# A low part of x behind those of the gelu output, eps added by single columns, and one more tile finished on ScalarE and GpSimd

**Profile.** One profiled execution on the slowest core, in us unless ns is written; L12 is line 12 of the kernel. 1 busy time (PEld: TensorE's weight loads), 2 busy tenths in 40 slices (PEclk: granted clock), 3 DMA queues, 4 the chain that ended last, 5 costly groups with the idle time before them and its releaser, 6 DMA issues. The chain is left out here.

```text
span 64.3 us, 916 instructions
## 1 busy us (share of the span) xinstructions
PE 55.3 (86%) x254; PEld 44.5 (69%) x254; DVE 51.7 (80%) x101; ACT 33.5 (52%) x53; POOL 44.1 (69%) x52
## 2 busy tenths in 40 slices
PE   0999999995999999999999999999999999980000
PEld 0979835873888888887888888788998889640000
DVE  0039999999099999979999997999999999999400
ACT  0070033969993019999910799990169772604000
POOL 5600007099879989998999899899988083493700
PEclk9999999999999999999999999999999999999975
DMA  0899999998999999999999999561001605244090
GB/s 0 265 386 194 297 301 387 384 431 347 410 448 416 405 418 410 418 443 386 409 410 413 420 441 403 224 278 79 0 10 48 283 0 217 110 163 163 0 331 0
DMA packets 5058, 17.92 MB, mean 279 GB/s; under 512 B 694, under 2 KB 694, under 8 KB 4668
## 3 DMA queue, kind: packets, MB, share of 16 engines
q1 hardware_dynamic: 4608, 16.80, 66.8%
q10 hardware_dynamic: 444, 1.06, 4.7%
HBM read 13.66 MB, written 4.19 MB: 278 GB/s over the span
## 5 line engine op out<-in xcount | busy, mean ns | idle before, releaser
L273 POOL TENSOR_TENSOR x_lo<-x_raw,x_hi 128x512 fp32r<-128x512 f32 x10 | 12.8, 1299 | 0.8 <-ACT x_hi L355 0.8
L709 PE MATMUL y_ps<-wu_hi,hid_lo 128*128 128x512 f32 x32 | 12.1, 400 | 0.7 <-DVE hid_lo L466 0.7
L676 PE MATMUL y_ps<-wu_hi,hid_hi 128*128 128x512 f32 x32 | 12.5, 395 | 0.0
L683 PE MATMUL y_ps<-wu_lo,hid_hi 128*128 128x512 f32 x32 | 12.2, 390 | 0.0
L284 POOL TENSOR_TENSOR wu_lo<-w_raw,wu_hi 128x512 fp32r<-128x512 f32 x8 | 10.9, 1361 | 1.7 <-ACT wu_hi L365 1.7
L477 DVE BATCH_NORM_STATS2 stats<-y_ps 128x6 f32<-128x512 f32 x16 | 10.5, 686 | 1.8 <-PE y_ps L683 1.8
L494 DVE SCALAR_TENSOR_TENSOR y_ps<-y_ps,mean_var,ln_gb 128x512 f32<-128x512 f32 x16 | 11.4, 748 | 0.0
L504 DVE SCALAR_TENSOR_TENSOR result<-y_ps,rstd,ln_gb 128x512 f32<-128x512 f32 x13 | 9.4, 739 | 0.1
L377 ACT ACTIVATE hid_hi<-hid_ps,w_raw 128x512 fp32r<-128x512 f32 x6 | 4.1, 688 | 9.3 <-PE hid_ps L637 8.2
L289 POOL TENSOR_TENSOR rstd<-var_eps,minus_half 128x2 f32<-128x2 f32 (+1 forms) x10 | 6.4, 640 | 2.7 <-DVE var_eps L485 2.7
L629 PE MATMUL hid_ps<-x_hi,wd_hi 128*128 128x512 f32 x20 | 8.2, 409 | 0.0
(11 more groups left out here) (51 smaller groups left out, 103.0 us busy)
## 6 DMA issues: line engine op xcount, KB each, us to landing
x_raw<-x_cols SPq DMA_DIRECT2D x6, 512.0 KB, 8.9
x_raw<-x_rows SPq DMA_DIRECT2D x3, 1024.0 KB, 10.8
out<-result SPq DMA_DIRECT2D x6, 512.0 KB, 4.7
w_raw<-weights SPq DMA_DIRECT2D x4, 512.0 KB, 9.4
ln_gb<-ln_rows SPq DMA_DIRECT2D x4, 512.0 KB, 13.4
w_raw<-weights SPq DMA_DIRECT2D x3, 516.0 KB, 11.6
x_raw<-x_cols ACTq DMA_DIRECT2D x2, 512.0 KB, 3.8
out<-result SPq DMA_DIRECT2D x4, 256.0 KB, 2.3
```

The costliest lines, as they stand in the source:

```text
L273: nc.gpsimd.tensor_tensor(x_lo[:, b % 2, k, :], x_raw[:, b, k, :], x_hi[:, b % 2, k, :].bitcast(F32), ALU.subtract).then_inc(x_lo_done, 1)
L676: nc.tensor.matmul(y_ps[:, t, :], hid_hi[:, p, j, t * P:(t + 1) * P], wu_hi[:, p, j, :], start=False, stop=False, skip_group_check=True)
L683: product = nc.tensor.matmul(y_ps[:, t, :], hid_hi[:, p, j, t * P:(t + 1) * P], wu_lo[:, p, j, :], start=False, stop=last, skip_group_chec ...
L709: product = nc.tensor.matmul(y_ps[:, t, :], hid_lo[:, p, j, t * P:(t + 1) * P], wu_hi[:, p, j, :], start=False, stop=last, skip_group_chec ...
```

**Starting point.**

- median of three runs: 66.01 us
- lowest and highest: 65.88 and 66.51 us
- the profiled execution: 66.02 us
- its span, first to last instruction: 64.3 us
- mean granted TensorE clock: 0.981 of full speed
- busy: TensorE products: 55.3 us (86% of the span)
- busy: VectorE: 51.7 us (80%)
- busy: GpSimd: 44.1 us (69%)
- busy: ScalarE: 33.5 us (52%)

**Reference program.**

```python
h = einsum('bsh,bhk->bsk', x, Wd[stream]) + bd      # 512 -> 256
h = gelu(h, approximate=False)
h = einsum('bsk,bkh->bsh', h, Wu[stream]) + bu      # 256 -> 512
h = x + h
mean, var = mean(h), mean((h - mean)**2)            # over the 512 features
h = (h - mean) * rsqrt(var + 1e-5) * g + b
```

**Change tried.** Three things are changed:

1. `split_x` is divided into `round_x` and `lo_x`. On VectorE the low part of batch 1's second chunk moves from before the two `hid_lo` of batch 0 to behind them.
2. `shift_var` takes one tile. Where one instruction added eps to the variances of two tiles (two columns), two instructions now add it to one column each.
3. Batch 2's tile 2 joins `SHARED`: VectorE no longer does its `finish`, ScalarE does a `scale` and GpSimd a `shift` for it, each just before that of tile 3. The numbers of the tiles behind it in `SHARED` rise by one. Two waits for `norm_done` follow: the store of batch 2's tiles 2 and 3 waits for `shifted` alone, and ScalarE's `copy_rows(3, 2)` waits for the `scale` of batch 2's tile 2.

```diff
--- before.py
+++ after.py
@@ -175,7 +175,7 @@
             return x_raw[:, b - 1, :, :].rearrange("q k s -> q (k s)").rearrange("q (t h) -> q t h", h=H)
 
 
-        SHARED = [(LAST - 1, 3), (LAST, 1), (LAST, 2)]
+        SHARED = [(LAST - 1, 2), (LAST - 1, 3), (LAST, 1), (LAST, 2)]
         LAST_ON_DVE = [0, 3]
 
         block = ctx.enter_context(nc.Block())
@@ -217,7 +217,7 @@
                 for c in range(2):
                     ts = slice(2 * c, 2 * c + 2)
                     if (b, 2 * c + 1) in SHARED:
-                        sp.wait_ge(norm_done, TT * b + 2 * c + 1)
+
                         sp.wait_ge(shifted, SHARED.index((b, 2 * c + 1)) + 1)
                     else:
                         sp.wait_ge(norm_done, TT * b + 2 * c + 2)
@@ -337,6 +337,7 @@
 
                     lo_wu(b + 1, 0)
                     inverse_std(b, 2, TT)
+            shift(LAST - 1, 2)
             shift(LAST - 1, 3)
             inverse_std(LAST, 0, 1)
             inverse_std(LAST, 1, 2)
@@ -443,6 +444,7 @@
             copy_rows(LAST, 0)
             copy_rows(LAST, 1)
             gelu_half(1, 0)
+            scale(LAST - 1, 2)
             scale(LAST - 1, 3)
             copy_rows(LAST, 2)
             copy_rows(LAST, 3)
@@ -452,11 +454,13 @@
 
         @block.vector
         def _(dve):
-            def split_x(b, k):
-                p, n = b % 2, KT * b + k + 1
+            def round_x(b, k):
                 dve.wait_ge(x_in[b][k // HALF], DMA)
-                nc.vector.tensor_copy(x_hi[:, p, k, :], x_raw[:, b, k, :]).then_inc(early_x_hi_done, 1)
-                dve.wait_ge(early_x_hi_done, n)
+                nc.vector.tensor_copy(x_hi[:, b % 2, k, :], x_raw[:, b, k, :]).then_inc(early_x_hi_done, 1)
+
+            def lo_x(b, k):
+                p = b % 2
+                dve.wait_ge(early_x_hi_done, KT * b + k + 1)
                 nc.vector.tensor_tensor(x_lo[:, p, k, :], x_raw[:, b, k, :], x_hi[:, p, k, :].bitcast(F32),
                                         ALU.subtract).then_inc(early_x_lo_done, 1)
 
@@ -480,10 +484,10 @@
                 dve.wait_ge(stats_done, TT * b + t + 1)
                 nc.vector.bn_aggr(mean_var[:, b % 2, t, :], stats[:, b % 2, t, :]).then_inc(mean_done, 1)
 
-            def shift_var(b, t0, t1):
-                dve.wait_ge(mean_done, TT * b + t1)
-                nc.vector.tensor_scalar(var_eps[:, b % 2, t0:t1], mean_var[:, b % 2, t0:t1, 1], EPS, None,
-                                        ALU.add).then_inc(var_done, t1 - t0)
+            def shift_var(b, t):
+                dve.wait_ge(mean_done, TT * b + t + 1)
+                nc.vector.tensor_scalar(var_eps[:, b % 2, t:t + 1], mean_var[:, b % 2, t, 1:2], EPS, None,
+                                        ALU.add).then_inc(var_done, 1)
 
             def centre(b, t):
 
@@ -533,26 +537,31 @@
                                             ALU.add).then_inc(sums_done, 1)
 
             for k in range(KT):
-                split_x(0, k)
+                round_x(0, k)
+                lo_x(0, k)
             choose_rows()
             split_bias()
-            split_x(1, 0)
-            split_x(1, 1)
+            round_x(1, 0)
+            lo_x(1, 0)
+            round_x(1, 1)
             for j in range(JT):
                 lo_hidden(0, j)
+            lo_x(1, 1)
             for b in range(LAST):
                 tile_stats(b, 0)
                 tile_stats(b, 1)
                 moments(b, 0)
                 moments(b, 1)
-                shift_var(b, 0, 2)
+                shift_var(b, 0)
+                shift_var(b, 1)
                 centre(b, 0)
                 centre(b, 1)
                 tile_stats(b, 2)
                 tile_stats(b, 3)
                 moments(b, 2)
                 moments(b, 3)
-                shift_var(b, 2, 4)
+                shift_var(b, 2)
+                shift_var(b, 3)
                 finish(b, 0)
                 finish(b, 1)
                 if b + 1 < LAST:
@@ -562,7 +571,8 @@
                     lo_hidden_half(0, 1)
                 centre(b, 2)
                 centre(b, 3)
-                finish(b, 2)
+                if (b, 2) not in SHARED:
+                    finish(b, 2)
                 if b + 1 < LAST:
                     lo_hidden(b + 1, 1)
                 else:
@@ -572,7 +582,7 @@
             for t in range(TT):
                 tile_stats(LAST, t)
                 moments(LAST, t)
-                shift_var(LAST, t, t + 1)
+                shift_var(LAST, t)
                 centre(LAST, t)
                 if t == 1:
                     lo_hidden_half(1, 1)
```

**Estimate beforehand.** TensorE was taken to set the pace of the middle, GpSimd 0.4 us per batch behind. A 0.93 us stall less 0.02 and 0.05 leaves 0.86, the other parts 0: 66.02 - 0.86 = 65.16 us, range 64.8 to 65.72.

**Outcome.** Change in run time: -1.3%.

The changed kernel has a median of 64.94 us (six runs, 64.73 to 66.59), the kernel before in the same comparison 65.87 us (six runs, 65.55 to 66.51). The ratio is 0.987, with a 95% interval of 0.9825 to 0.9911: 0.87 us faster, with an interval from 0.59 to 1.15. The difference of the two medians is 0.93. Ratios leave out runs over 1.5% above the fastest of their kernel, and in the second and third sets of the experiments, where the kernel before has times from 64.99 to 66.98 us, that takes out about half of its runs, so that the ratios there lie above what the medians say. The forecast was 65.16 us and 0.86 us. The profiled execution took 64.73 us with a span of 63.0 us (before 66.02 and 64.3).

The account below looks back on a forecast made before the run.

Parts of the forecast that it names:

- L683's product: Sign near 15 us: no TensorE idle there, and L683 at about 15.1.
- the load behind wd_lo: Sign in batch 1's second half: TensorE's weight load, wanted at 21.70, goes near 21.87 with a small stall.
- the last hid_lo: Sign near the end: hid_lo of the last quarter goes at 54.2 on VectorE, released by ScalarE.
- The stall is worth 0.93: Near 15 us: TensorE's load for the first hid_lo goes at 14.40 instead of 15.45, removing a 0.93 us stall.
- hid_lo runs undisturbed beside wu_lo: Batch 0, from about 13.35: GpSimd does not slow hid_lo; the second one's load goes at about 15.91, costing 0.02.
- The moved pass holds GpSimd's x_lo, and ScalarE covers it: Near 16 us: x_lo slips from 16.20 to 16.5; nothing lost, as wd_lo waits for ScalarE until 18.02.
- wd_lo is next, 0.05: Batch 1's second half: wd_lo ends at 21.83, making TensorE's load 0.17 late, costing 0.05 and leaving 0.86.
- Part 2 off the path: Single-column eps saves VectorE 0.9 us in each of three batches, becomes idle before hid_lo, costed at 0 on time.
- Part 3 at no cost and no gain: Batch 2's tile 2 off VectorE: cost 0, bounds 0 and +0.3; no gain, as last hid_lo waits for the gelu.
- the covers of 1.0 us: Near 50 to 54 us: ScalarE's copies and batch 3's tile 0 rstd are each ready 1.0 us before needed.
- Rival (b): VectorE's saving counts at the end: 0.86 + 0.9 + 0.65 = 2.4 us off, 63.6; partly, 64.3. Chance 0.07.

Follow-up runs that it names:

- only_order: Kernel before with only the low part of batch 1's second x chunk moved behind the two hid_lo: 65.17 us against 66.04, ratio 0.990.
- gpsimd_waits: Kernel before, VectorE's order kept, GpSimd's first wu_lo waits for the low part of batch 1's second chunk: 65.36 us against 66.00, ratio 0.998.
- after_again: The changed kernel run once more, in the second set, beside the kernel before: 65.21 us against 65.94, ratio 0.996.
- gpsimd_spare: Changed kernel with a spare 0.53 us GpSimd fill in batches 0 to 2, ahead of the second wd_lo: 66.28 us, kernel before 66.00, ratio 1.013.
- no_order: Kernel before with single-column eps and batch 2's tile 2 off VectorE, low part of x still ahead of hid_lo: 65.96 us against 66.04, ratio 1.000.
- spare_on_after: Changed kernel with two unused VectorE statistics passes in each of batches 0 to 2: 65.25 us, kernel before 65.94, ratio 0.992.
- only_columns: Kernel before with only the eps addition split into single columns: 65.77 us against 66.04, ratio 0.997.
- spare_on_before: Kernel before with two unused VectorE statistics passes in each of batches 0 to 2: 68.31 us against 65.94, ratio 1.038.
- only_tile2: Kernel before with only batch 2's tile 2 finished by ScalarE and GpSimd instead of VectorE: 66.05 us against 66.04, ratio 0.997.
- three_columns: Changed kernel with eps added over three columns at a time, one of them zero padding, in batches 0 to 2: 65.51 us, before 65.94, ratio 0.996.

**Why the prediction was right.**

The forecast of 0.86 us was met by 0.87, and by its own steps: with 0.42 added for the earlier head, the times that it named come out in the trace of the changed kernel, L683's product at 15.09 (15.1 forecast), the load behind wd_lo at 21.87 (21.87), the last hid_lo at 54.18 (54.2). That the two sizes agree to 0.01 is luck, though. The measured one has an interval from 0.59 to 1.15, and in the second set the same kernel gained 0.73 by the medians and 0.28 by the ratio, with an interval that reaches no change. The time itself, 64.94, lies 0.22 below the 65.16, 0.15 of it because the kernel before came out at 65.87 and not at 66.02.

- **The stall is worth 0.93.** Shown for an execution with the collision: 0.93 between the traces of before and after, and only_order has the gain alone. That it was the two engines' lock and not the place of the pass is shown by gpsimd_waits. That such a lock exists is also what the Trainium skill says in SBUF — State Buffer, Who interferes with whom; the pass of 1.67 instead of 0.69 us agrees.
- **hid_lo runs undisturbed beside wu_lo.** Right: 0.69 at 13.29, with wu_lo from 12.79 to 15.48. The second hid_lo's load came at 15.50, 15.92 with the head added (15.91 forecast), and cost some 0.03 to 0.05 (0.02 forecast).
- **The moved pass holds GpSimd's x_lo, and ScalarE covers it.** Right: x_lo takes 1.42 at 15.78 with the lock in it, and wd_lo still waits 0.39 for ScalarE.
- **wd_lo is next, 0.05.** Right in kind: the load is 0.08 late and costs nothing, or 0.15 late and costs 0.03 in after_again. At batch 1, 0.83 was left where the forecast had 0.86; some 0.03 went in products up to 20 us that came a little slower, which nothing in the forecast had. GpSimd follows with nothing to spare, 12.00 of 12, and gpsimd_spare shows that it bounds.
- **Part 2 off the path.** Right: 0.15 us each, 0.27 or less in the time by itself, and no_order, with it, gains nothing clear of the scatter.
- **Part 3 at no cost and no gain.** Right: the covers of 1.0 us were 1.2 for rstd, and the last hid_lo waits 0.42 for the gelu. Rival (b), which summed VectorE's relief to the end, falls with no_order and spare_on_after.

Two things the prediction left out. It took the collision as certain. In the trace of only_columns, which has the old order, it did not happen:

```profile
12.55 1.06 ACT L365 ACTIVATE wu_hi<-w_raw 128x1024 fp32r<-128x1024 f32 x1 [0.97 <-DMA w_raw<-weights]
...
12.98 0.69 DVE L460 TENSOR_TENSOR x_lo<-x_raw,x_hi 128x512 fp32r<-128x512 f32 x1
...
13.69 2.54 POOL L284 TENSOR_TENSOR wu_lo<-w_raw,wu_hi 128x512 fp32r<-128x512 f32 x2 [3.76 <-ACT wu_hi L365]
```

ScalarE waited 0.97 us for batch 0's up weights there and rounded them at 12.55 (11.72 before), GpSimd started behind VectorE, and the pass took 0.69. spare_on_before, too, has its pass at 0.69, after a wait of 0.69 us for those weights. Of the five traces in which the old order could collide, three do (before, only_tile2, no_order).

What part 1 is worth when the weights are late can be read from spare_on_after, which has the new order and in which ScalarE waited 0.94 us for them. From batch 0's first up product to the first one with wu_lo, only_columns, old order:

```profile
13.76 0.47 PE L678 MATMUL y_ps<-wu_hi,hid_hi 128*128 128x512 f32 x1
...
15.51 0.62 PE L685 MATMUL y_ps<-wu_lo,hid_hi 128*128 128x512 f32 x2
```

and spare_on_after, new order:

```profile
14.63 0.47 PE L689 MATMUL y_ps<-wu_hi,hid_hi 128*128 128x512 f32 x1
...
16.39 0.63 PE L696 MATMUL y_ps<-wu_lo,hid_hi 128*128 128x512 f32 x2
```

That is 1.75 and 1.76 us, where before had 2.31 with the collision and the changed kernel 1.38. With late weights hid_lo waits for the gelu in both orders, and the order gives nothing. So part 1 gives 0.9 us in an execution with the collision and, by this pair, nothing in one with late weights. This may be why the kernel before has times down to 65.0 in two of the three sets, and why after_again gained 0.73 only; that is argued from these traces, not tried. The order of arrival at a lock should have been a term of the range.

And of the profiled 1.29 us, 0.42 came from an earlier head that the change did not touch. Taking the difference of two spans would have overstated the change by half; the first instruction that both kernels share tells how much to take off.

**What to carry to other kernels.**

Here an instruction that lasted over twice its usual time with no wait of its own was in a collision. On meeting one, look at which pass on the other engine ends at the same moment, and put it where the other engine is idle or where nobody waits behind it. When an engine's busy time falls and the time doesn't, look for where its idle time grew and who releases it. And ask what is full next before adding up gains: here GpSimd had 0.4 us a batch left, and took up the 0.9 us with nothing over.

**What the runs showed of the hardware.**

- An addition can lose the shared port for two passes of the other engine, not one: 2.64 us for two columns at 30.53 in spare_on_before, when it arrived 0.07 us ahead of the seam, and 2.83 us for three columns in three_columns, some 0.24 ahead of the seam near 30.9. Arriving late is not enough: in only_order one that came about as far ahead of its seam (near 30.5) got in and took 0.29.

```profile
30.67 2.83 DVE L499 TENSOR_SCALAR var_eps<-mean_var 128x3 f32<-128x3 f32 x1
```

```profile
30.27 0.29 DVE L490 TENSOR_SCALAR var_eps<-mean_var 128x2 f32<-128x2 f32 x1
```

- An addition over three columns takes the port (932 ns on average), over one column it doesn't (147 ns).
- A cast of four numbers takes it too. In the trace of the changed kernel it lasted 1.26 us and ended with GpSimd's pass, where the same cast took 0.16 before:

```profile
8.39 1.26 POOL L320 TENSOR_TENSOR wd_lo<-w_raw,wd_hi 128x512 fp32r<-128x512 f32 x1 [5.57 <-ACT wd_hi L417]
8.43 1.26 DVE L525 CAST index_f<-index 128x4 f32<-128x4 int32 x1
```

- A weight load that came 0.08 us late cost TensorE nothing, and one 0.15 late cost 0.03: each load starts a product ahead of its own.
